# Session GRU and dense ranker: transposes one step ahead, the last h copied on chip, and the features normalised by ScalarE

**Profiler page.** One profiled execution on the slowest core, in us unless ns is written; L12 is line 12 of the kernel. 1 busy time (PEld: TensorE's weight loads), 2 busy tenths in 40 slices (PEclk: granted clock), 3 DMA queues, 4 the chain that ended last, 5 costly groups with the idle time before them and its releaser, 6 DMA issues.

```text
span 1145.5 us, 14042 instructions
## 1 busy us (share of the span) xinstructions
PE 989.2 (86%) x4995; PEld 440.3 (38%) x5010; DVE 654.8 (57%) x1118; ACT 463.4 (40%) x673; POOL 426.5 (37%) x399
## 2 busy tenths in 40 slices
PE   1567777899999799999698999567699999999996
PEld 0122222233333222332122222112177777777773
DVE  4132333366666578778499988676664434334341
ACT  0233332455555455565365665324531212121212
POOL 6777777567677276575003000880000000000000
PEclk9977787899999899999899999789899999999998
DMA  6997799476798598798643332112102121212110
GB/s 99 96 79 98 69 70 95 63 92 110 104 102 93 119 115 141 129 91 118 169 138 98 103 105 74 56 55 82 34 30 79 44 73 39 78 39 78 39 43 0
DMA packets 46338, 95.61 MB, mean 83 GB/s; under 512 B 14606, under 2 KB 18122, under 8 KB 46284
## 3 DMA queue, kind: packets, MB, share of 16 engines
q0 software_dynamic: 11520, 23.62, 30.5%
q1 hardware_dynamic: 34764, 71.29, 20.0%
HBM read 77.83 MB, written 15.86 MB: 82 GB/s over the span
## 4 chain that ended last, share of the span: by engine, by line
PE 80%; DVE 9%; ACT 3%; SPq 3%; issue 3%; DMA 2%; DVEq 0%; ACTq 0%
PE ps L631 20%; PE ps L535 19%; PE ps L564 10%; PE ps L573 9%; PE ps L538 8%; PE ps L661 4%; PE ps L492 2%; DVE r L955 2%; PE ps L544 2%; DVE r L958 2%; PE ps L637 2%; DVE h L969 2%; DVE r L964 1%; ACT XH L716 1%; PE ps L549 1%
## 5 line engine op out<-in xcount | busy, mean ns | idle before, releaser
L411 POOL DMA_INDIRECT ring<-in_emb_item,ids_ok x312 | 316.7, 1015 | 144.2 <-issue 89.0
L955 DVE SCALAR_TENSOR_TENSOR r<-ps,bhh,r 128x512 f32<-128x512 f32 x120 | 90.0, 750 | 284.4 <-PE ps L573 282.1
L736 ACT ACTIVATE r<-ps,brz 128x512 f32<-128x512 f32 x120 | 82.4, 687 | 291.7 <-PE ps L564 291.7
L564 PE MATMUL ps<-h,wh 64*64 64x512 f32 x928 | 133.7, 615 | 38.6 <-DVE h L969 38.6
L535 PE MATMUL ps<-xs,wx 128*64 128x512 f32 x480 | 123.0, 635 | 18.4 <-DMA xs<-layer_h_T 16.7
L535 PE MATMUL ps<-XH,wx 128*64 128x512 f32 x432 | 126.3, 714 | 11.4 <-ACT XH L716 9.6
L631 PE MATMUL ps<-x_hi,w_lo 128*128 128x512 f32 x330 | 131.7, 399 | 1.6 <-DVE w_lo L1009 1.6
L631 PE MATMUL ps<-x_hi,w_hi 128*128 128x512 f32 x330 | 129.6, 393 | 0.0
L631 PE MATMUL ps<-x_lo,w_hi 128*128 128x512 f32 x330 | 129.5, 392 | 0.0
L573 PE MATMUL ps<-h,wh 64*64 64x512 f32 x464 | 122.2, 605 | 0.0
L746 ACT ACTIVATE r<-r,bih 128x512 f32<-128x512 f32 x120 | 86.6, 721 | 44.8 <-DVE r L958 44.7
(11 more groups left out here) (146 smaller groups left out, 1157.1 us busy)
## 6 DMA issues: line engine op xcount, KB each, us to landing
xs<-layer_h_T SPq DMA_DIRECT2D x232, 128.0 KB, 2.8
layer_h_T<-h SPq DMA_DIRECT2D x60, 256.0 KB, 4.9
w1r<-in_w SPq DMA_DIRECT2D x16, 960.0 KB, 4.7
ring<-in_emb_item,ids_ok POOLq DMA_INDIRECT x312, 6.3
act_rows<-small_ids SPq DMA_DIRECT2D x28, 128.0 KB, 6.7
w2r<-in_w SPq DMA_DIRECT2D x17, 128.0 KB, 2.2
xs<-h SPq DMA_DIRECT2D x8, 128.0 KB, 5.6
E<-in_emb_item,ids_ok POOLq DMA_INDIRECT x32, 5.1
```

The source lines that it names most:

```text
L411: pool.indirect_dma_start(dst, None, table, bass.IndirectOffsetOnAxis(ap=idx.bitcast(U32), axis=0)).then_inc(done, 16)
L564: last = nc.tensor.matmul(ps_rz(q, bank)[rows, :], wh[l][f * H:(f + 1) * H, 0, gate * H:(gate + 1) * H], old[f * H:(f + 1) * H, :], start= ...
L736: nc.scalar.activation(r[:, c, :], ps_rz(q, 0), ACT.Sigmoid, bias=brz[:, l, 0:1]).then_inc(s_r[c], 1)
L955: V.scalar_tensor_tensor(r[:, c, :], ps[:, PS_HN, :], bhh[:, l, 2:3], r[:, c, :], ALU.add, ALU.mult)\
```

**Timings so far.**

| what | value |
|---|---|
| median of 3 runs | 1148.32 us (1147.53 to 1148.76) |
| profiled execution | 1147.38 us; span of its trace 1145.5 us |
| granted TensorE clock, mean | 0.945 |
| TensorE busy | 989.2 us (86%) |
| VectorE busy | 654.8 us (57%) |
| ScalarE busy | 463.4 us (40%) |
| GpSimd busy | 426.5 us (37%) |
| chain that ended last | PE 80%, DVE 9%, ACT 3%, SPq 3%, issue 3%, DMA 2% |

**Task.**

```python
sess = concat([emb_item[past_interactions_sess], emb_act[past_actions_sess]], axis=2)   # 1024 x 30 x 256
sess = _bigru_layer(sess, ...layer 0)     # forward and backward GRU, H = 64 each
sess = _bigru_layer(sess, ...layer 1)
pooled_sess = max(sess, axis=1)
concat = [e_item, pooled, e_price, e_city, e_last, e_impidx, item*pooled, item*last, pooled_sess,
          e_lci, e_lcimp, e_lii, item*lci, impidx*lii, e_cp]              # 15 features x 128
x = _bn(concat); h = relu(x @ w1.T + b1)                                  # 1920 -> 1852, batch norm over 1024 rows
h = concat([cont, h, sum_sq, sq_sum, second, cont**2, neighbor_prices])
return sigmoid(relu(_bn(h) @ w2.T + b2) @ wout + bout)
```

**Change tried.** The transposes of a pair are issued during the item before the one that uses them: the first half between that item's input product and h product, the second half behind the h product; ScalarE copies the first half ahead of the gates and the second behind tanh. At a hand-over ScalarE copies the last h into xs; steps 0 and 1 are loaded from DRAM earlier, and step 28 is copied by DMA when it is made. GpSimd's gathers of the later feature columns wait for layer 1's first input product. In each of the first ten items behind ALONE ScalarE normalises one feature and makes its high part, and VectorE makes the low part one item later; the split of the first dense tile's weights follows there. VectorE takes the session's maximum behind the cell in these items.

```diff
+QUARTERS_AT = {q: ((0, q + 1, 0), (0, q + 1, 1)) for q in range(HALF - 1)}
+for k in range(HALF):
+    QUARTERS_AT[AT[0, 0, HALF + k]] = ((1, k, 0), (1, k, 1))
-PAST_ISSUED = (None, 4, 5, 7, 8, 10, 11, 12, 14, 15)
-PAST_AT = {AT[1, 0, step]: k + 1 for k, step in enumerate((6, 7, 9, 10, 12, 13, 14, 16, 17))}
+PAST_AT = {AT[1, 0, 7 + k]: k + 1 for k in range(NPAST - 1)}
+NORM_AT = {ALONE + 1 + k: k for k in range(FD - 1)}
+W_HI_AT, W_LO_AT = ALONE + FD, ALONE + FD + 1
...
+            def load_early_steps(c):
+
+                for i in range(2):
+                    sp.wait_ge(s_hs[c][i], 32)
+                for S in range(2):
+                    sp.dma_start(xs[0:H, c, S, 0], h0_dram[c, 0, 0, :, S]).then_inc(s_xs[c][S], 16)
+                    sp.dma_start(xs[H:P, c, S, 1], h0_dram[c, 1, 0, :, S]).then_inc(s_xs[c][S], 16)
+
+            def copy_last_but_one(c):
+
+                sp.wait_ge(s_h[c], T - 1)
+                sp.dma_start(xs[0:H, c, 1, 1], h[0:H, c, (T - 2) % 4]).then_inc(s_xs[c][1], 16)
+                sp.dma_start(xs[H:P, c, 1, 0], h[H:P, c, (T - 2) % 4]).then_inc(s_xs[c][1], 16)
...
                     if S1 % 2:
                         store_pair(c1, S1 // 2)
-                    if S1 == T - 1:
-                        sp.wait_ge(s_hs[c1][0], 224)
-                        sp.wait_ge(s_hs[c1][1], 224)
-                        for k in range(2):
-                            load_x(c1, k)
+                    if S1 == T - 4:
+                        load_early_steps(c1)
+                    if S1 == T - 2:
+                        copy_last_but_one(c1)
...
             feature(G_CP, T + NPAST + G_CP, "emb_cp")
             feature(G_LCI, T + NPAST + G_LCI, "emb_item")
+            pool.wait_ge(s_px[0], T + 1)
             feature(G_CITY, T + NPAST + G_CITY, "emb_city")
...
-            for k in range(FD - 1):
-                x = XH[:, NS + k, :]
-                link(G.tensor_scalar(x, x, ac[:, 0, NS + k:NS + k + 1], std[:, NS + k:NS + k + 1], ALU.mult, ALU.add))
-                if k < EARLY:
-                    link(G.tensor_copy(x_hi[:, k, :], x))
-                    G.tensor_tensor(x_lo[:, k, :], x, x_hi[:, k, :], ALU.subtract).then_inc(s_plo, 1)
-            pool.sem_inc(s_plo, 1)
...
             for q, (l, c, S) in enumerate(ORDER):
-                ahead = None
-                if l == 0 and S < HALF and (c == 0 or S == 0):
+                first, second = QUARTERS_AT.get(q, (None, None))
+                if q == 0:
                     for f in range(2):
-                        transpose_quarter(c, S, f)
-                elif l == 0 and c == 0 and S > HALF:
-                    ahead = S - HALF
-                    transpose_quarter(1, ahead, 0)
+                        transpose_quarter(0, 0, f)
+                if first is not None and q > HALF:
+                    transpose_quarter(*first)
...
+                    if S == 0:
+                        pe.wait_ge(s_xc[c], 1)
+                    pe.wait_ge(s_xs[c][S % 2], 64 * (S // 2 + 1) - (32 if S % 2 == 0 else 0))
                     x_product(q, [xs[:, c, S % 2, f, :] for f in range(2)])
-                if ahead is not None:
-                    transpose_quarter(1, ahead, 1)
+                if q == HALF:
+                    h_product(q)
+                if first is not None and q <= HALF:
+                    transpose_quarter(*first)
+                if second is not None and q >= HALF:
+                    transpose_quarter(*second)
...
-                h_product(q)
+                if q != HALF:
+                    h_product(q)
+                if second is not None and q < HALF:
+                    transpose_quarter(*second)
...
+            def last_x(c):
+
+                act.wait_ge(s_h[c], T)
+                slot = (T - 1) % 4
+                nc.scalar.activation(xs[H:P, c, 0, 0, :], h[H:P, c, slot, :], ACT.Copy)
+                nc.scalar.activation(xs[0:H, c, 0, 1, :], h[0:H, c, slot, :], ACT.Copy).then_inc(s_xc[c], 1)
+
+            def normalise_feature(k):
+
+                x, t = XH[:, NS + k, :], NS + k
+                if k == 0:
+                    act.wait_ge(s_fx, 6)
+                    act.wait_ge(s_rows, 1)
+                nc.scalar.activation(x, x, ACT.Identity, bias=std[:, t:t + 1], scale=ac[:, 0, t:t + 1])\
+                    .then_inc(s_nact, 1)
+                act.wait_ge(s_nact, k + 1)
+                nc.scalar.activation(x_hi[:, k, :], x, ACT.Copy).then_inc(s_xhi, 1)
...
                 gates(q)
                 if q in SQUARE_AT:
                     square(*SQUARE_AT[q])
+                if q and ORDER[q - 1] in ((0, 0, T - 1), (0, 1, T - 1)):
+                    last_x(ORDER[q - 1][1])
                 new(q)
+                if first is not None and q == HALF:
+                    evacuate(*first)
+                if second is not None and q <= HALF:
+                    evacuate(*second)
+                if q in NORM_AT:
+                    normalise_feature(NORM_AT[q])
+                if q == W_HI_AT:
+                    split_hi(0, 0, 16, None)
...
+            def feature_low(k):
+
+                dve.wait_ge(s_xhi, k + 1)
+                V.tensor_tensor(x_lo[:, k, :], XH[:, NS + k, :], x_hi[:, k, :], ALU.subtract).then_inc(s_app, 1)
...
-            take_max(1, T - 1)
+                if q >= ALONE:
+                    take_max(1, ORDER[q][2])
+                if q - 1 in NORM_AT:
+                    feature_low(NORM_AT[q - 1])
+                if q == W_LO_AT:
+                    split_lo(0, 0, None)
```

More of the change, by code:

```diff
@@ L40 @@
 NG = FT - 1
-EARLY = 8
 SUMMED = 6
@@ L233, in rec_kernel @@
         s_hs = [[sem(f"chunk{c}_h_pair{i}_stored") for i in range(2)] for c in range(C)]
+        s_xc = [sem(f"chunk{c}_last_h_copied") for c in range(C)]
         s_start = sem("zeros_ready")
@@ L243, in rec_kernel @@
         s_sum = sem("sum_rows_placed")
-        s_plo = sem("early_features_split")
         s_oth = sem("other_rows")
@@ L247, in rec_kernel @@
         s_sqrt = sem("deviation")
-        s_app = sem("late_feature_low_part")
+        s_app = sem("x_low_part")
         s_w1 = [sem(f"w1_loaded{i}") for i in range(2)]
@@ L317, in load_x @@
                 for f, step in ((0, S), (1, T - 1 - S)):
[L318 to L327, removed]
+                    back = T - 1 - step
+                    sp.dma_start(dst[0:H, f], h0_dram[c, 0, step // 2, :, step % 2]).then_inc(done, 16)
+                    sp.dma_start(dst[H:P, f], h0_dram[c, 1, back // 2, :, back % 2]).then_inc(done, 16)
+            def load_early_steps(c):
[8 more added lines that the diff above has]
+                sp.dma_start(xs[H:P, c, 1, 0], h[H:P, c, (T - 2) % 4]).then_inc(s_xs[c][1], 16)
             def store_pair(c, p):
@@ L366, in _ @@
                     sp.wait_ge(s_px[c], T + S + 1)
+                    if S == 0:
+                        for i in range(2):
+                            sp.wait_ge(s_hs[c][i], 224)
                     if S + 2 == T - 2:
@@ L427, in past_column @@
             def past_column(k):
-                pool.wait_ge(s_px[0], T + PAST_ISSUED[k])
                 pool.wait_ge(s_t, QUARTERS)
@@ L441, in _ @@
             feature(G_LAST, T + NPAST + G_LAST, "emb_item")
-            pool.wait_ge(s_px[0], T)
             feature(G_ITEM, T + NPAST + G_ITEM, "emb_item")
@@ L447, in _ @@
             G = nc.gpsimd
[L448 to L454, removed]
             G.memset(other[:], 0.0).then_inc(s_c2, 1)
@@ L606, in _ @@
                 else:
-                    pe.wait_ge(s_xs[c][S % 2], 64 * (S // 2 + 1))
+                    if S == 0:
+                        pe.wait_ge(s_xc[c], 1)
+                    pe.wait_ge(s_xs[c][S % 2], 64 * (S // 2 + 1) - (32 if S % 2 == 0 else 0))
                     x_product(q, [xs[:, c, S % 2, f, :] for f in range(2)])
-                if ahead is not None:
-                    transpose_quarter(1, ahead, 1)
+                if q == HALF:
[4 more added lines that the diff above has]
+                    transpose_quarter(*second)
                 if q in JOB_AT:
@@ L664, in dense2 @@
                 last.then_inc(s_m2, 1)
+            pe.wait_ge(s_z[1], 2 * T - 1)
+            pe.wait_ge(s_t2[1], 2 * T - 1)
             pe.wait_ge(s_embn, 1)
-            for c in range(C):
-                pe.wait_ge(s_max[c], T + 1)
             table_product(0, 16, 2, 2)
@@ L672, in _ @@
             for k in range(FD):
[L673 to L676, removed]
+                pe.wait_ge(s_app, k + 1)
                 for half in range(2):
@@ L746, in new, with split_hi @@
                 nc.scalar.activation(n[:, c, :], r[:, c, :], ACT.Tanh, bias=bih[:, l, 2:3]).then_inc(s_n[c], 1)
+            def split_hi(m, par, w_w1, w_m1):
+                act.wait_ge(s_w1[par], w_w1)
+                if w_m1 is not None:
+                    act.wait_ge(s_m1, w_m1)
+                nc.scalar.activation(w_hi[:, par], w1r[:, par, NS:FT], ACT.Copy).then_inc(s_hi, 1)
```

(29 more changed lines are left out.)

**After the run.** Run time went down by 2.7%.

| | before | after |
|---|---|---|
| median | 1148.54 us (1147.53 to 1150.05) | 1117.39 us (1116.48 to 1121.29) |
| ratio of the runs | | 0.9734 (95%: 0.9709 to 0.976) |
| profiled execution, span | 1147.38, 1145.5 us | 1121.29, 1119.3 us |
| mean granted clock | 0.945 | 0.954 |
| TensorE, VectorE, ScalarE, GpSimd busy | 989.2, 654.8, 463.4, 426.5 us | 986.7, 651.3, 485.8, 378.8 us |

What follows compares the result with a forecast made beforehand. The prediction saw the matrix engine waiting on copies, on the last h's DMA at hand-overs, and in items beside busy GpSimd; 15 + 14 + 20 + 7 = 56 us off 1148 gave 1092 us, between 1077 and 1110.

Steps and rivals of the forecast that it cites:

- the strongest rival: Rival A of the experiments: the new order of loads on SyncE's queue holds up x loads; 1113 to 1120 us; no chance given.
- the unlikely side: Slower case, chance 0.02: packed gathers delay x loads and past columns, added work stretches fourteen items by 3 us; about 1155 us.
- Transposes one step ahead: Chunk 0 alone: one copy left behind tanh, 0.7 us net from 14 items, 10 us, plus 5 from the clock.
- the start of the mixed items: Start of the mixed steps: chunk 1's first pair is transposed sooner, 2 us saved, counted within the 14 us.
- Last h copied by ScalarE: At the two hand-overs: ScalarE copies replace the wait for DMA, leaving gaps of about 2.5 us; 4 and 8 us saved.
- Features by ScalarE beside the items alone: Chunk 1 alone: normalising and copying one feature, about 2.1 us, fits ScalarE's 2.98 us idle before each gate; 20 us saved.
- First dense tile: First dense tile: no longer waits for the weights' split and starts some 7 us earlier.

**Why the prediction was wrong.**

The prediction was 1092 us, from 1077 to 1110; the time is 1117.39. The direction was right, the size was not.

**The main cause.** The change lets 104 row gathers of late feature columns, which GpSimd starts, run without a rest beside the first items of layer 1. In every 20 us from 389 to 529 they keep the DMA engines at a share of 0.93 to 0.99, without the rest that the former order leaves (0.78 and 0.71 from 429 to 469). The loads of x (layer 0's h coming back from DRAM, which layer 1 needs two steps later) are issued and land late: 13.6, 23.3 and 15.4 us from issue to landing for three of them on the chain that ended last. TensorE waited 20.6 us for such loads, and this part took 28 us longer than before. With the gathers put back in their former order (and the steps at which VectorE takes them) the kernel took 1096.32 us, 21 us less than with the whole change; with nothing but their new order added to the kernel before it took 1174.9 us, 25 us more than that kernel. The order of loads on SyncE's queue, the strongest rival, is not the cause: it was the same at 1096.32 us, where TensorE never waited for an x load.

**The step that failed** is that the reordered gathers were left out of the sum. "The 104 gathers now packed behind the first hand-over delay x loads" stood only in the sentence on the unlikely side, with slower at a chance of 0.02. That sentence's 1155 us is the forecast sum without its 20 us for the items alone, plus fourteen times 3 us (1148 - 36 + 42 = 1154). That leaves about 1 us for the x loads and past columns, and in the trace the late x loads cost 28 us. The trace of the kernel before gave a warning: over this part DMA already stood at 0.82, at 0.97 to 0.98 in single stretches of 20 us, and TensorE had no idle time, so a load that comes late for its input product has no gap to hide in. It gave no price, because the paced gathers at these shares stalled nothing.

The Trainium skill, "DMA: Bandwidth & Descriptors", section "Issuing engines are not separate DMA queues", says that transfers started by ScalarE, SyncE and GpSimd run on the same 16 DMA engines and interleave. The trace agrees: with GpSimd's gathers in a row, 17 of SyncE's 68 x loads in this part took over 2 us to issue, and 3 with the gathers paced. How a full DMA system holds up the issue was not shown.

**Each half of the reordering costs time, and both together cost more than their sum.** One half is the pause: the gathers behind it wait for layer 1's first input product. The other is that the past columns no longer wait for their steps. With only the pause the kernel took 1099.76 us; with only those waits gone, 1100.86; with neither 1096.32, with both 1117.39. So the halves cost 3.4 and 4.5 us by themselves and 21.1 together. In the stretch of the stalls alone (items 56 to 75, by the start of each item's tanh in the profiled runs) they cost 8.8 and 10.4 us, and both together 27.5. So the whole is more than its halves added up, but not by as much as the kernels' times suggest. One reason for the difference is the dense part, which took 3.1 us longer with the former order than with either half, at a granted clock of 0.94 in its first 30 us where the whole change has 1.00. The pause leaves a stall near 430 us, the missing waits one near 507; together they stall six input products. With a half of every past column's gathers left out and all else as in the change, the later stalls vanish (1094.49 us). Why the 88 gathers without a pause pass 430 us unharmed, at a share of 0.99 from 409 to 429 us, is open.

**Transposes one step ahead: right.** Forecast 15 us in the items of chunk 0 alone; measured 13.99. The steps were 11.05, 10.8 and 12.27 us in turn and are 10.24 now, so the gain per item is 1.1 us on average against 0.7 plus a share for the clock (granted 0.80 before, 0.83 after). How much of the gain the clock gave was not separated. The first transposes, now between the two products, take 0.6 us against a forecast of 0.7. ScalarE's single copy behind tanh is now what the input product waits for, as these rows of the kernel after show (start, duration, idle time and releaser):

```profile
152.01 3.50 PE L530 MATMUL ps<-XH,wx 128*64 128x512 f32 x8 [2.30 <-ACT XH L716]
...
156.85 0.66 PE L487 MATMUL ps<-ident,ring 128*128 128x128 f32 x4
157.44 1.09 PE L559 MATMUL ps<-h,wh 64*64 64x512 f32 x8
```

The 2 us forecast for the start of the mixed items did not come: item 16 follows item 15 after 12.28 us before and 12.29 after.

**Last h copied by ScalarE: right.** Forecast 4 and 8 us at the two hand-overs, measured 3.84 and 8.54. TensorE's gap, forecast at 2.5 us, is 2.67 us and ends with the second copy. The pause of the gathers has no part in it: without it the first hand-over saves 3.85 or 3.86 us.

**Features by ScalarE beside the items alone: right.** Forecast 20 us, measured 20.87. In the kernel before, while GpSimd normalised and split, VectorE's operations with two inputs in SBUF were slowed: the session maximum took 2.14 us on average over five items against 0.68 in the items after them, and the addition that reads PSUM 0.69 in both. One item with GpSimd busy and one without (start, duration):

```profile
745.05 0.69 DVE L958 TENSOR_TENSOR r<-r,ps 128x512 f32<-128x512 f32 x1
...
746.49 2.83 DVE L924 TENSOR_TENSOR XH<-XH,h 128x512 f32<-128x512 f32 x1
...
773.27 0.69 DVE L958 TENSOR_TENSOR r<-r,ps 128x512 f32<-128x512 f32 x1
...
774.48 0.68 DVE L924 TENSOR_TENSOR XH<-XH,h 128x512 f32<-128x512 f32 x1
```

The Trainium skill, "GPSIMD Engine Reference", section "Key points", names contention with VectorE instructions that have two SBUF inputs; the trace agrees, by these durations. TensorE's clock rose as well, from 0.81 over these items to 0.99; the two shares were not separated. The added work fits: ScalarE's normalisation and copy take 1.23 and 1.06 us where it idled 2.98. Besides, an item now takes 5.87 us instead of 6.11 even where GpSimd had been idle before. The maximum had stood ahead of the cell's last steps on VectorE, and behind the cell it no longer holds them up: the step after tanh starts 0.83 us behind tanh's start where it was 1.09.

**First dense tile: right.** Forecast 7 us, measured 8.53 between the last item and the end. The first product of the split parts starts 7.06 us earlier against the last tanh (at 822.88 us before, 805.21 after), as these rows of the kernel before and of the kernel after show:

```profile
828.60 0.79 PE L631 MATMUL ps<-x_hi,w_lo 128*128 128x512 f32 x1 [1.63 <-DVE w_lo L1009]
```

```profile
803.87 0.50 PE L634 MATMUL ps<-x_hi,w_lo 128*128 128x512 f32 x1
```

The rest is not in the forecast. In the 30 us behind the last tanh the granted clock was 0.83 before and is 1.00 after; with the gathers in their former order it was 0.94, and this part saved 5.4 us.

Without the gathers' new order the sum held: the kernel with the former order takes 1096.32 us, 4 us over the forecast and inside its range. By the same marks its four terms gave 14.3, 12.4, 21.3 and 5.4 us against the 15, 14, 20 and 7 forecast, and 2.2 us were lost in the items between.

**What to carry to other kernels.**

When transfers are moved, check not only that they arrive in time for their own user but which other transfers of that stretch run on the same DMA engines, and how much slack those have. Here a stretch with DMA at 0.82 and TensorE never idle carried the gathers without a stall when they were paced, and lost 28 us when they ran in a row; the mean share told of the danger, but not of its size. Waits that pace a background transfer can look superfluous and be what protects the foreground loads; undoing two such measures at once cost 21 us where each alone cost 3 to 5 (27.5 against 8.8 and 10.4 in the stretch itself). A change of many parts is best judged part by part, by one mark per step in both traces: five gains and one large loss hid in a single ratio here.

**What the runs showed that was not expected.**

- With DMA at 0.99 the issue of a load took longer, and not only its landing: SyncE spent 2.42 to 3.74 us on each of an item's four loads of 128 KB, and 0.45 to 0.60 on the same four with the gathers paced.
- A wait of TensorE is paid for again by the clock: the eight matmuls of an input product took 3.68 us after gaps of 5.06 and 8.84 us and 1.94 after gaps of 0.89 to 1.90. The granted clock was 0.50 during the slow ones, its lower level of 1.2 GHz, and 1.00 during the others. The window of the second slow one:

```profile
511.27:514.95 3.68, 3.68 (x10) 1.21 (x12) 0.00 (x0) 0.00 (x0) 3.07 (x4) 0.50 0.94 77
```

- The loss isn't proportional to the gathers: 104 in a row cost 21 us, 88 in a row 4.5 (27.5 and 10.4 us in the stretch of the stalls).
